# One normalisation in place of two ahead of layer 1's queries, and broadcast rows spread by TensorE

## The chip, the cores and the metric

The kernel runs on one core of a Trainium2 chip. The time is the device time of one execution in microseconds; the median of several executions is compared. Everything is float32 but the key mask. Engines: PE (TensorE), DVE (VectorE), ACT (ScalarE), POOL (GpSimd), SP (SyncE, which here only issues DMAs).

## What is computed

A two-layer perceiver over 8 sequences of 32 tokens, width 128, with a context of 8 x 512 rows. `_layernorm` has no scale or shift; `layer_norm` inside the second cross attention has both.

```python
x = x + L0_xattn(_layernorm(x), ctx, ctx)        # 16 heads of 8
x = x + L0_attn(_layernorm(x))                   # differential attention, causal, lambda per head
x = x + L0_ffn(_layernorm(x))                    # 8 experts, top 2, and a shared one
x = x + L1_xattn(ctx, _layernorm(x), mask)       # normalises its latents once more, 16 heads of 64
x = x + L1_attn(_layernorm(x))                   # low-rank, with running sums
x = x + L1_ffn(_layernorm(x))                    # 8 experts of 512, top 2

# inside L0_attn
lam = exp(sum(q1 * k1)) - exp(sum(q2 * k2)) + 0.8
# inside L1_xattn: latents is already _layernorm(x)
def layer_norm(t, gamma, beta):
    return (t - mean(t)) * rsqrt(var(t) + 1e-5) * gamma + beta
ln = layer_norm(latents, g_latent, b_latent)
q = ln @ Wq                                      # and ln is appended to the keys and values
```

The first normalisation leaves mean 0 and variance v/(v + eps). The second therefore divides by the root of v/(v + eps) + eps, and both together divide x - mean by the root of v (1 + eps) + eps squared, where v is x's variance.

## The kernel before

The 256 tokens are two tiles of 128 (`t` = 0, 1; four sequences each). All loops are unrolled, and each engine runs a list of named blocks in an order that is written out by hand: `PE_ORDER`, `ACT_ORDER`, `DVE_ORDER`, `POOL_ORDER` (lines 42 to 133). A block such as `p0T.3.2` calls the function of that name on each engine that has a part in it. Blocks that copy out of PSUM stand in ACT's or in DVE's list, not in both. `FIRST` and `CHAIN` are only assertions on these orders.

PE writes its results to a ring of seven PSUM banks in the order of its blocks; a block may use a bank once the block seven places before it has been copied out (`wait_bank_free`, `wait_copied`). The engines therefore cannot run far apart.

The blocks that matter here, in the order of the data:

- SP issues nearly all loads in one queue (lines 459 to 522): x, three weights, `ctx` 0 to 3, then eight rows broadcast to all 128 partitions (`bc`, `gb`, `alpha`; semaphore `bc_loaded`), `ctx` 4 and 5, `w2`, `ctx` 6 and 7, the expert weights, small rows, layer 0's self attention with four broadcast lambda rows (`self_loaded`), ten `lin` loads, the mask, layer 1's weights. ACT issues only the three rows of `b0_loaded`.
- `start`: weights transposed, x normalised, queries. `prep.b.k`: context of sequence b transposed (k = 0), keys (1), values (2). `cstat.b` (DVE) and `cnorm.b.k` (POOL): statistics and normalisation of the context for layer 1, with scale and shift from `bc`. `heads_q` makes the blocks of queries that `scores0` needs.
- `scores0.b.g`, `p0T.b.c`, `av0.b.c`: layer 0's cross attention; `heads0`, `out0` close it for a tile.
- For each tile then a chain of steps: `ln.1`, `xT.1`, `dproj`, `dval`, `dscore`, `dsoft`, `dprob`, `daT`, `dpv`, `drms`, `doT`, `dout` (differential attention, with lambda from `lam_dots` and `lam_end`), `ln.2`, `xT.2`, `gate0`, `best0`, `hid0`, `act0`, `y0` (experts), `ln.3`, `ln.4`, `lat`, `q1`, `qk`, and layer 1's `lat1`, `scores1`, `p1T`, `av1` and so on.
- `weight.*.e`: transposes of a weight on PE with a copy to SBUF, which have no place in the chain and fill PE's waits. `m12`, `wkT`, `g` are products or transposes for layer 1.

In `ln.k` (lines 866 to 871 and 1052) DVE takes the statistics and adds eps, and POOL raises to the power -1/2 (line 550). `xT` and `lat` then subtract and multiply. `ln.4` first writes the normalised x to `xln` and takes its statistics again; `lat` normalises `xln` a second time. The waits on `ln_var` and `ln_rstd` count these steps for each tile.

## Time and profile before

| | us |
|---|---|
| median of three runs | 309.01 (305.81 to 309.65) |
| the profiled execution | 304.84 |
| its span, first to last instruction | 302.6 |
| PE busy | 271.6 (90%) |
| DVE busy | 209.7 (69%) |
| ACT busy | 137.3 (45%) |
| POOL busy | 97.2 (32%) |
| mean granted PE clock | 0.966 |

A window view gives for a stretch how long each engine was busy and in how many instructions, and the clock that PE was granted as a share of full speed. A timeline line is one group of like instructions: its start, how long it lasted, what it wrote and read, and in brackets how long the engine had idled before it and for whom. A DMA line ends with the time from the issue to the landing. All times come from one execution, the one of 304.84 us.

### The profile page before, as it was taken

What the parts mean: (1) busy time and instruction counts of PE and PEld (TensorE: products, weight loads), DVE (VectorE), ACT (ScalarE), POOL (GpSimd) and SP (SyncE); (2) the same over time, 40 slices, a digit from 0 to 9 for tenths busy, and PEclk for the clock granted to TensorE, in tenths of its full rate; (3) what the DMA queues carried; (4) which work ended last, traced back from release to release, by engine and by line L of the source; (5) the groups of instructions that cost most, each with busy time, mean ns of one, the idle gap of its engine ahead of it and who ended that gap; (6) DMA issues with size and microseconds to landing.
All of it is one profiled execution on the core that took longest, in us unless ns stands there. A gap on an engine that the chain in (4) does not pass through costs nothing.

```text
span 302.6 us, 5885 instructions
## 1 busy us (share of the span) xinstructions
PE 271.6 (90%) x2036; PEld 197.7 (65%) x2036; DVE 209.7 (69%) x626; ACT 137.3 (45%) x358; POOL 97.2 (32%) x164
## 2 busy tenths in 40 slices
...
GB/s 188 90 348 233 124 325 177 70 71 0 143 37 0 37 3 0 1 2 0 2 0 0 3 0 3 0 1 2 0 2 0 0 0 2 1 2 1 11 0 9
DMA packets 16796, 14.30 MB, mean 47 GB/s; under 512 B 2344, under 2 KB 14336, under 8 KB 16640
## 3 DMA queue, kind: packets, MB, share of 16 engines
...
q10 hardware_dynamic: 6, 0.00, 0.0%
HBM read 13.81 MB, written 0.13 MB: 46 GB/s over the span
## 4 chain that ended last, share of the span: by engine, by line
PE 60%; DVE 22%; issue 6%; DMA 3%; ACT 3%; SPq 3%; POOL 2%; POOLq 0%; DVEq 0%; ACTq 0%
PE banks L1272 47%; PE banks L1277 14%; DMA w12T<-in_L_ffn_sw 3%; SPq L460 3%; DVE nmax L983 3%; ACT big L719 2%; DVE stats L866 1%; DVE pT L861 1%; POOL small L550 1%; DVE tmp L1187 1%; DVE x_sb L1176 1%; POOL rstd L550 1%; DVE tmp L1197 1%; DVE kblk L1043 1%; ACT k0T L664 1%
## 5 line engine op out<-in xcount | busy, mean ns | idle before, releaser
L1277 PE MATMUL banks<-ident,big 128*128 128x128 f32 (+1 forms) x288 | 40.5, 275 | 0.0
L1277 PEld LDWEIGHTS banks<-ident,big 128*128 128x128 f32 (+1 forms) x288 | 32.4, 138 | 9.7 <-issue 7.7
L550 POOL TENSOR_TENSOR rstd<-rstd,minus_half 128x1 f32<-128x1 f32 (+2 forms) x21 | 15.6, 745 | 72.0 <-DVE rstd L871 59.9
L719 ACT ACTIVATE big<-big,nmax 128x544 f32<-128x544 f32 x32 | 23.9, 748 | 29.6 <-DVE nmax L1002 29.4
L629 POOL TENSOR_SCALAR big<-big,rinv 128x544 f32<-128x544 f32 x32 | 22.8, 732 | 40.9 <-DVE rinv L978 40.8
L664 ACT ACTIVATE pT<-banks 128x512 f32<-128x512 f32 (+2 forms) x43 | 24.0, 577 | 17.3 <-PE banks L1277 13.2
L1272 PE MATMUL banks<-pT,ctx_sb 128*128 128x512 f32 x64 | 31.6, 593 | 0.0
L719 ACT ACTIVATE big<-banks,nmax 128x512 f32<-128x512 f32 x32 | 21.7, 690 | 21.6 <-DVE nmax L983 21.5
L1002 DVE CUSTOM_DVE_ANT_0 big<-banks,negmask,nlat 128x512 f32<-128x512 f32 x32 | 23.8, 747 | 8.1 <-PE banks L1272 7.4
L861 DVE COPY pT<-banks 128x512 f32<-128x512 f32 (+1 forms) x31 | 20.8, 683 | 6.0 <-PE banks L1277 3.1
L983 DVE TENSOR_REDUCE nmax<-banks 128x1 f32<-128x512 f32 x32 | 19.9, 681 | 3.5 <-PE banks L1272 3.5
L1272 PE MATMUL banks<-xT,w13T 128*128 128x128 f32 x144 | 18.9, 280 | 1.5 <-DVE tmp L1189 0.9
L1272 PEld LDWEIGHTS banks<-xT,w13T 128*128 128x128 f32 x144 | 17.1, 192 | 2.9 <-DVE tmp L1189 1.9
L1272 PE MATMUL banks<-w12T,hid 128*128 128x128 f32 x128 | 17.0, 278 | 0.5 <-DVE hid L1244 0.3
L1272 PE MATMUL banks<-k0T,qblk 32*128 32x512 f32 x64 | 16.2, 669 | 1.1 <-ACT big L719 1.1
L1272 PEld LDWEIGHTS banks<-w12T,hid 128*128 128x128 f32 x128 | 15.4, 192 | 2.5 <-ACT hid L834 1.0
L1272 PE MATMUL banks<-xT,w11T 128*128 128x128 f32 x128 | 17.0, 278 | 0.0
L1272 PEld LDWEIGHTS banks<-xT,w11T 128*128 128x128 f32 x128 | 15.5, 192 | 2.3 <-issue 2.0
L834 ACT ACTIVATE hid<-banks,cols 128x128 f32<-128x128 f32 x40 | 11.5, 368 | 11.5 <-PE banks L1272 11.5
L1272 PE MATMUL banks<-ctxT,k0T 128*128 128x512 f32 x32 | 15.6, 601 | 0.0
L1272 PE MATMUL banks<-ctxT,wraw 128*128 128x512 f32 x32 | 15.6, 595 | 0.0
L550 POOL TENSOR_TENSOR small<-small,minus_half 128x16 f32<-128x16 f32 x2 | 5.8, 2908 | 29.4 <-DVE small L1133 29.4
...
## 6 DMA issues: line engine op xcount, KB each, us to landing
...
```

What stands on the lines that cost most here:

```text
L460: sp.dma_start(dst, src).then_inc(loaded, 16)
L550: return nc.gpsimd.tensor_tensor(dst, src, minus_half[:, 0:src.shape[1]], ALU.pow)
L629: nc.gpsimd.tensor_scalar(t, t, rinv[:, k:k + 1], 1.0, ALU.mult, ALU.mult).then_inc(p_ready, 1)
L664: copied(nc.scalar.activation(dst, src, ACT.Copy), key)
L719: return nc.scalar.activation(dst, src, ACT.Exp, bias=nmax[:, k:k + 1], scale=scale, accum_out=rsum[:, k:k + 1])
L834: ins = nc.scalar.activation(hid[:, e % 2, k, :], bank(key)[:, P * k:P * k + P], ACT.Relu, bias=cols[:, 22 + KH * e + k:23 + KH * e + k])
L861: copied(nc.vector.tensor_copy(dst, src), key)
L866: ins = nc.vector.bn_stats(stats[:, at + i, :], src)
L983: nc.vector.tensor_reduce(nmax[:, k:k + 1], bank(("scores0", b, g)), AX, ALU.max, negate=True).then_inc(s_max, 1)
L1002: copied(nc.vector.tensor_tensor_reduce(out=big[:, (b % 2) * G + g, 0:S], in0=bank(key), in1=negmask[:, b, :], scale=-1.0, scalar=nlat[:, ...
L1272: return nc.tensor.matmul(dst, lhsT, rhs, start=start, stop=stop, tile_position=at)
L1277: return nc.tensor.transpose(dst, src, ident[0:k, 0:k])
```

## The change

- Loads: the eight broadcast rows leave SP's queue. ACT issues them ahead of its first block, as rows on one partition. The four lambda rows stay in SP's queue, also on one partition.
- New blocks `bcast.0` and `bcast.1`: PE multiplies the single row by a column of ones (512 columns, then 256 and 9), and ACT and DVE copy the result to a tile `bcast`, whose views are `bc`, `gb` and `alpha`. Those who waited for `bc_loaded` wait for one of the two copies.
- Lambda is computed on one partition; a new block `lam_rows` spreads it on PE and DVE.
- `ln.4` is gone for both tiles: `ln.3` forms v (1 + eps) + eps squared, and `lat` normalises `x_sb` once.
- All four order tables are new. Marks of what moved: PE runs `bcast.0` in place of `w2T.0` and `w2T.1` after `prep.1.0`, and `m12.0` as its 28th block in place of its 56th; DVE gets `daT.0` from ACT and runs `dval.1` ahead of `y0.0.8`; ACT runs `dsoft.1.0` ahead of `q1.0.0`.

```diff
 PE_ORDER = """
...
-start prep.0.0 prep.0.1 prep.0.2 prep.1.0 weight.w2T.0 weight.w2T.1 prep.1.1 scores0.0.0 scores0.0.1 scores0.0.2
+start prep.0.0 prep.0.1 prep.0.2 prep.1.0 bcast.0 prep.1.1 prep.1.2 prep.2.0 scores0.0.0 scores0.0.1 scores0.0.2
+weight.w2T.0 scores0.0.3 scores0.1.0 scores0.1.1 scores0.1.2 bcast.1 weight.w13T.0 weight.w13T.1 scores0.1.3
+prep.2.1 prep.2.2 p0T.0.0 weight.w13T.2 prep.3.0 p0T.0.1 weight.m12.0 p0T.0.2 weight.w13T.3 prep.3.1 prep.3.2
...
+dval.1 y0.0.7 y0.0.8 dscore.1 lat.0 q1.0.0 q1.0.1 qk.0.0 qk.0.1 qk.0.2 qk.0.3 lat1.0 scores1.0.0 scores1.0.1
...
 ACT_ORDER = """
+loads start prep.0.0 prep.0.1 prep.1.0 prep.2.0 prep.1.1 bcast.0 scores0.0.0 scores0.0.1 scores0.0.2 scores0.0.3
...
+lat.0 dsoft.1.0 q1.0.0 q1.0.1 qk.0.1 qk.0.0 qk.0.2 qk.0.3 dsoft.1.1 scores1.0.0 scores1.0.1 scores1.0.2 scores1.0.3
...
 DVE_ORDER = """
+start cstat.0 cstat.1 cstat.2 cstat.3 cstat.4 prep.0.2 cstat.5 heads_q.0 prep.1.2 scores0.0.0 heads_q.1 scores0.0.1
...
+weight.woT.0 scores0.6.1 scores0.6.2 scores0.6.3 prep.7.2 dproj.0 dval.0 dsoft.0.0 dsoft.0.1 lam_rows dprob.0.0
+dprob.0.1 weight.g.0 scores0.7.0 scores0.7.1 scores0.7.2 daT.0 scores0.7.3 drms.0 weight.w12T.3 weight.w12T.4
...
+act0.0.1 hid0.0.3 act0.0.2 hid0.0.4 out0.1 y0.0.0 act0.0.3 hid0.0.5 y0.0.1 ln.1.1 act0.0.4 y0.0.2 xT.1.1 act0.0.5
+hid0.0.6 hid0.0.7 act0.0.6 y0.0.3 hid0.0.8 y0.0.4 act0.0.7 act0.0.8 y0.0.5 y0.0.6 dproj.1 y0.0.7 dval.1 y0.0.8
+ln.3.0 lat.0 dsoft.1.0 dsoft.1.1 dprob.1.0 dprob.1.1 lat1.0 scores1.0.0 scores1.0.1 scores1.0.2 scores1.0.3 lat1.1
...
 POOL_ORDER = """
+start cnorm.0.0 cnorm.0.1 cnorm.0.2 consts cnorm.1.0 cnorm.1.1 cnorm.1.2 cnorm.2.0 cnorm.2.1 cnorm.2.2 cnorm.3.0
+cnorm.3.1 cnorm.3.2 cnorm.4.0 cnorm.4.1 mask.0 cnorm.4.2 cnorm.5.0 bias cnorm.5.1 cnorm.5.2 cnorm.6.0 cnorm.6.1
+mask.1 mask.2 mask.3 ln.1.0 cnorm.6.2 drms.0 ln.2.0 cnorm.7.0 hid0.0.0 hid0.0.1 hid0.0.2 hid0.0.3 hid0.0.4 ln.1.1
...
 # SP
                 load_ctx(b)
-            for i, n in enumerate(("L0_xattn_bo", "L1_xattn_bout", "L1_xattn_g_media", "L1_xattn_b_media",
-                                   "L1_xattn_g_latent", "L1_xattn_b_latent")):
-                load(bc[:, i, :], d[n].partition_broadcast(P), bc_loaded)
-            load(gb[:], d["L0_ffn_gate_b"].partition_broadcast(P), bc_loaded)
-            load(alpha[:], d["L1_attn_alpha"].partition_broadcast(P), bc_loaded)
...
-                load(lam_in[:, i, :, :], d["L0_attn_lambda_" + n].partition_broadcast(P), self_loaded)
+                load(lam_in[:, i, :, :], d["L0_attn_lambda_" + n].rearrange("(o h) e -> o h e", o=1), self_loaded)
 # POOL
             def bias():
-                pool.wait_ge(bc_loaded, 16 * 8)
+                wait_copied(pool, ("bcast", 0))
...
             def ln(k, t):
-                pool.wait_ge(ln_var[t], k)
+                pool.wait_ge(ln_var[t], LN_NTH[k])
...
                 if k == 0:
-                    if b == 0:
-                        pool.wait_ge(bc_loaded, 16 * 8)
...
                 if k == 1:
+                    if b == 0:
+                        wait_copied(pool, ("bcast", 0))
 # ACT
             def loads():
...
+                for k, n in enumerate(("L0_xattn_bo", "L1_xattn_bout", "L1_xattn_g_media", "L1_xattn_b_media",
+                                       "L1_xattn_g_latent", "L1_xattn_b_latent")):
+                    load(one_row[:, k, :], d[n].rearrange("(o n) -> o n", o=1), bc_loaded)
+                load(one_row2[:, 0:E], d["L0_ffn_gate_b"].rearrange("(o n) -> o n", o=1), bc_loaded)
+                load(one_row2[:, E:], d["L1_attn_alpha"].rearrange("(o n) -> o n", o=1), bc_loaded)
...
+            def bcast_(k):
+                n = min(512, 6 * D + E + 1 - 512 * k)
+                copy_job(("bcast", k), bcast[:, 512 * k:512 * k + n], bank(("bcast", k))[:, 0:n])
 # DVE
-            def variance(srcs, at):
+            def variance(srcs, at, twice=False):
...
+                dst, var = rstd[:, at:at + len(srcs)], mv[:, at:at + len(srcs), 1]
+                if twice:
+                    return nc.vector.tensor_scalar(dst, var, 1.0 + LN_EPS, LN_EPS * LN_EPS, ALU.mult, ALU.add)
+                return nc.vector.tensor_scalar(dst, var, LN_EPS, None, ALU.add)
...
             def ln(k, t):
-                src = x_sb[:, t, :] if k != 4 else xln[:, t, :]
-                if k == 4:
-                    dve.wait_ge(ln_rstd[t], 3)
-                    step(normalised(xln[:, t, :], x_sb[:, t, :], 34 + t))
-                variance([src], 34 + t).then_inc(ln_var[t], 1)
+                variance([x_sb[:, t, :]], 34 + t, k == 3).then_inc(ln_var[t], 1)
...
+            def lam_rows():
+                copy_job(("lam_rows",), lam[:, 1, :], bank(("lam_rows",))[:, 0:16])
+                wait_copied(dve, ("lam_rows",))
...
             def lat_(t):
-                dve.wait_ge(ln_rstd[t], 4)
-                step(normalised(lat[:, t, :], xln[:, t, :], 34 + t))
+                dve.wait_ge(ln_rstd[t], LN_NTH[3])
+                wait_copied(dve, ("bcast", 1))
+                step(normalised(lat[:, t, :], x_sb[:, t, :], 34 + t))
 # PE
+            def bcast_(k):
+                key = ("bcast", k)
+                pe.wait_ge(bc_loaded, 16 * 8)
+                wait_bank_free(pe, key)
+                src = one_row.rearrange("o k n -> o (k n)")[:, 512 * k:min(512 * k + 512, 6 * D)]
+                ins = mm(bank(key)[:, 0:src.shape[1]], ident[0:1, 0:1].to_broadcast([1, P]), src)
+                if k:
+                    ins = mm(bank(key)[:, 2 * D:2 * D + E + 1], ident[0:1, 0:1].to_broadcast([1, P]), one_row2)
+                filled(ins, key)
```

## Rows read from the trace of the kernel before

**Rows 1.** The page's busy times of the engines, with share and instructions.
```profile
PE 271.6 (90%) x2036; PEld 197.7 (65%) x2036; DVE 209.7 (69%) x626; ACT 137.3 (45%) x358; POOL 97.2 (32%) x164
```
**Rows 2.** Windows by stage: length, busy (instructions) by engine, PE clock, DMA share, GB/s.
```profile
0.00:14.00 14.00, 8.46 (x26) 5.55 (x26) 7.43 (x49) 3.92 (x8) 1.95 (x12) 1.00 0.48 133
14.00:20.00 6.00, 0.03 (x1) 0.06 (x1) 2.74 (x12) 0.56 (x1) 3.13 (x7) 0.80 0.99 321
20.00:25.00 5.00, 5.00 (x16) 2.55 (x16) 2.16 (x4) 0.00 (x0) 4.38 (x14) 0.56 1.10 349
25.00:90.00 65.00, 61.36 (x606) 45.63 (x604) 53.75 (x124) 39.03 (x98) 38.16 (x59) 1.00 0.42 125
90.00:150.00 60.00, 47.72 (x444) 37.73 (x445) 49.12 (x140) 25.95 (x69) 15.08 (x23) 0.89 0.02 6
150.00:302.60 152.60, 149.00 (x950) 106.20 (x948) 94.54 (x300) 67.83 (x184) 34.53 (x52) 1.00 0.01 2
```
**Rows 3.** Timeline of PE at the start: start, length, instruction, idle before.
```profile
11.16 1.91 PE L1272 MATMUL banks<-w0T,ctxT 128*128 128x128 f32 x8
...
19.97 1.94 PE L1277 MATMUL banks<-ident,w12T 128*128 128x128 f32 x8 [6.04 <-DMA w12T<-in_L_ffn_sw]
...
23.55 1.56 PE L1272 MATMUL banks<-k0T,qblk 32*128 32x512 f32 x6
...
31.46 1.05 PE L1272 MATMUL banks<-w0T,ctxT 128*128 128x128 f32 x8
```
**Rows 4.** DMA issues: size, and us from issue to landing.
```profile
w12T<-in_L_ffn_sw SPq DMA_DIRECT2D x1, 64.0 KB, 9.4
...
alpha<-in_L_attn_alpha SPq DMA_DIRECT2D x1, 0.5 KB, 8.6
...
uu<-in_L_attn_U_t SPq DMA_DIRECT2D x1, 16.0 KB, 3.2
```
**Rows 5.** Windows around the broadcast loads; columns as in the stages above.
```profile
2.00:8.00 6.00, 3.22 (x11) 2.15 (x12) 4.02 (x23) 2.30 (x5) 0.92 (x2) 1.00 0.82 255
8.00:14.00 6.00, 5.24 (x17) 3.41 (x15) 3.40 (x26) 1.50 (x4) 0.00 (x0) 1.00 0.29 53
14.00:25.00 11.00, 5.03 (x16) 2.62 (x16) 4.89 (x15) 0.56 (x1) 7.51 (x20) 0.69 1.04 334
```
**Rows 6.** Timeline: issues on ACT's and SP's queues, and ACT's first copy.
```profile
1.33 0.21 ACTq L667 DMA_DIRECT2D w12T<-in_L_xattn_bk  x1
...
5.17 0.49 ACT L664 ACTIVATE w0T<-banks 128x384 f32<-128x384 f32 x1 [2.02 <-PE banks L1277]
...
7.47 0.43 SPq L460 DMA_DIRECT2D gb<-in_L_ffn_gate_b  x1
...
7.95 0.43 SPq L460 DMA_DIRECT2D alpha<-in_L_attn_alpha  x1
...
34.08 0.43 SPq L460 DMA_DIRECT2D uu<-in_L_attn_U_t  x1
```
**Rows 7.** Chain of waits, one piece: two instructions, one 128x512 product.
```profile
225.17 0.86 PE banks L1272 x2
```
**Rows 8.** Timeline of POOL at the first tile's first normalisation.
```profile
79.06 1.54 POOL L550 TENSOR_TENSOR rstd<-rstd,minus_half 128x1 f32<-128x1 f32 x2 [8.09 <-DVE rstd L871]
```
**Rows 9.** Timeline of DVE, tile 0, between `y0.0.8` and layer 1's queries.
```profile
136.17 0.34 DVE L874 TENSOR_SCALAR xln<-x_sb,mv,rstd 128x128 f32<-128x128 f32 x1 [0.72 <-POOL rstd L550]
...
137.90 0.35 DVE L874 TENSOR_SCALAR lat<-xln,mv,rstd 128x128 f32<-128x128 f32 x1 [0.66 <-POOL rstd L550]
...
138.82 1.28 DVE L1092 TENSOR_TENSOR vblk<-banks,maskv 128x512 f32<-128x512 f32 x2
```
**Rows 10.** Timeline at `daT.0`, and PE's window (busy, clock, DMA) behind it.
```profile
96.72 1.12 PE L1277 MATMUL banks<-ident,kblk 128*128 128x128 f32 x4 [1.46 <-DVE kblk L1126]
...
98.04 0.59 ACT L664 ACTIVATE kblk<-banks 128x512 f32<-128x512 f32 x1
...
96.50:102.50 6.00, 5.78 (x58) 0.50 0.01 3
```

More of the change, by code:

```diff
@@ L32 @@
 LN_EPS = 1e-5
+LN_NTH = {1: 1, 2: 2, 3: 3, 5: 4, 6: 5}
 RING = 7
@@ L53 @@
-weight.w11T.7 weight.w12T.0 prep.7.1 out0.0 av0.4.0 av0.4.1 p0T.4.3 prep.7.2 weight.w12T.1 xT.1.0 scores0.6.0
-scores0.6.1 scores0.6.2 scores0.6.3 dproj.0 dval.0 weight.w12T.2 p0T.5.0 dscore.0 p0T.5.1 p0T.5.2 p0T.5.3 p0T.6.0
-av0.4.2 av0.4.3 av0.5.0 scores0.7.0 scores0.7.1 scores0.7.2 av0.5.1 av0.5.2 p0T.6.1 p0T.6.2 daT.0 scores0.7.3 dpv.0
-av0.5.3 av0.6.0 weight.w12T.3 p0T.6.3 weight.w12T.4 av0.6.1 av0.6.2 av0.6.3 p0T.7.0 doT.0 p0T.7.1 weight.w12T.5
-dout.0 p0T.7.2 xnT.0 av0.7.0 av0.7.1 sums0.1 xT.2.0 p0T.7.3 gate0.0 hid0.0.0 hid0.0.1 hid0.0.2 spread0.1 hid0.0.3
@@ new lines @@
+p0T.2.2 weight.w11T.4 p0T.2.3 prep.6.1 av0.2.0 p0T.3.0 av0.2.1 p0T.3.1 weight.w11T.5 prep.6.2 av0.2.2 av0.2.3
+p0T.3.2 prep.7.0 p0T.3.3 scores0.4.0 scores0.4.1 scores0.4.2 scores0.4.3 scores0.5.0 av0.3.0 av0.3.1 sums0.0
+scores0.5.1 scores0.5.2 scores0.5.3 spread0.0 weight.w11T.6 av0.3.2 av0.3.3 p0T.4.0 p0T.4.1 p0T.4.2 weight.w13T.8
+weight.w11T.7 prep.7.1 weight.w12T.0 out0.0 p0T.4.3 weight.woT.0 weight.w2T.2 av0.4.0 av0.4.1 scores0.6.0
+scores0.6.1 prep.7.2 xT.1.0 scores0.6.2 scores0.6.3 dproj.0 dval.0 weight.w12T.1 dscore.0 p0T.5.0 p0T.5.1 lam_rows
@@ L76 @@
+gate1.1 hid1.1.0 hid1.1.1 hid1.1.2 y1.1.0 y1.1.1 hid1.1.3 hid1.1.4 y1.1.2 hid1.1.5 y1.1.3 y1.1.4 hid1.1.6 hid1.1.7
+y1.1.5 cwT1.1 y1.1.6 y1.1.7 b1.1
 """
 ACT_ORDER = """
-loads start prep.0.0 prep.0.2 prep.1.0 scores0.0.0 scores0.0.1 scores0.0.2 scores0.0.3 prep.2.0 scores0.1.0
-scores0.1.1 weight.w13T.0 scores0.1.2 scores0.1.3 prep.2.2 p0T.0.0 weight.w13T.1 rows prep.3.1 prep.3.2 p0T.0.3
-prep.4.0 weight.w13T.3 weight.w13T.5 p0T.1.1 weight.w13T.4 weight.wkT.1 p0T.1.3 weight.w11T.0 weight.w13T.7 prep.5.0
@@ L98 @@
+scores1.6.3 p1T.5.4 scores1.7.0 xT.6.0 scores1.7.1 p1T.6.1 scores1.7.2 p1T.6.3 yT.5 scores1.7.3 hid1.0.1 hid1.0.0
+gate1.0 p1T.7.0 hid1.0.2 yT.6 p1T.7.3 cwT1.0 yT.7 hid1.0.3 hid1.0.4 xT.5.1 hid1.0.6 hid1.0.7 xT.6.1 gate1.1 hid1.1.1
+cwT1.1
 """
 DVE_ORDER = """
[L100 to L102 removed]
```

187 lines of the change are left out of this document (93 added, 94 removed).

## The prediction

> **What bounds the kernel now.** I read the page's busy times first: the span is 302.6 us and TensorE (PE) is busy for 271.6 us of it [rows 1]. The windows by stage then say where PE's 31.0 us of idle time lie [rows 2]: 14.00 - 8.46 = 5.5 us in the first 14 us, 6.0 us between 14 and 20, nothing between 20 and 25, 3.6 us up to 90, 12.3 us between 90 and 150, and 3.6 us in the last 152.6. So there are three regimes. Up to 20 us PE waits for data. From 25 to 90 and from 150 on PE's own stream sets the time, and what DVE, ACT or POOL save there is hidden. Between 90 and 150 PE idles because the first token tile's dependent steps pass through DVE (49.1 of 60 us busy) while little other PE work is at hand.
>
> PE's idle time at 14 to 20 is one wait: the transposes of `w2raw` start at 19.97 us, after 6.04 us of idling on the transfer of `L0_ffn_sw2` [rows 3]. That 64 KB transfer took 9.4 us from issue to landing [rows 4]. The DMA windows show why: between 8 and 14 us the engines moved 53 GB/s, against 255 before and 334 after [rows 5]. What is in the queue then are the broadcast rows; the last, `alpha`, four bytes to each of 128 partitions, took 8.6 us [rows 4]. What SP issues behind them waits, `ctx` 4 and 5 and `w2` included.
>
> **The broadcast rows.** Eight loads leave SP's queue. Each took 0.43 us there, 0.48 with the gap [rows 6], so SP is 3.8 us earlier for all that follows. The four lambda loads stay, as one-row loads. Without the hole the data that PE waited for (x, three weights, six `ctx` chunks, `w2`, `sw2`: 0.13 + 0.19 + 1.57 + 0.59 = 2.5 MB) pass at 334 GB/s [rows 5] in 7.4 us from about 3 us on, so `sw2` lands at 11 to 13 us, before PE has finished the block ahead of it (it has no work left at 14 [rows 2]). The new PE order also puts `bcast.0`, `prep.1.1`, `prep.1.2` and `prep.2.0` ahead of `w2T.0`. I take the whole stall as gone: -6.0 us. The bounds are -6.0 and, if only the issue time comes off, -3.8. Next in line is `scores0.0.0`, whose queries stand on DVE behind `cstat.4` and `cstat.5`; these wait for the same transfers, and DVE, busy for 7.43 of the first 14 us [rows 2], has room. I take them ready near 16, and PE at the scores near 17 in place of 23.55 [rows 3].
>
> The clock goes with the stall. In 20 to 25 us PE is granted 0.56 of its clock [rows 2], mostly the lower level of 1.2 GHz, after 6 us of idling. Five microseconds of work at 0.56 are 2.8 at full clock, a loss of 2.2. The work before 14 us is as slow: eight matmuls take 1.91 us at 11.16 and 1.05 us at 31.46 [rows 3]. Some of that slow work will go on after 14 us, 0.3 us of loss, so I take -1.9, with the bounds 0 (slow until 25 all the same) and -2.2. By the Trainium skill ("TensorE: Matmul & The Clock Gate", Part 1) the default state is throttled and activity releases it. These durations agree with that, while the granted-clock column of the first 14 us says 1.00; by the column alone nothing slow would be carried past 14 us and the term would be -2.2.
>
> Added: eight one-row loads on ACT's queue ahead of its first copy. A one-row load there costs 0.21 us, SP's broadcast ones 0.43 [rows 6]; eight are 1.7 to 3.8 us. ACT idled 2.02 us before its first copy at 5.17 [rows 6], so 0 to 1.8 us come through, and without the stall the start is on the path. I take +0.3, near ACT's own row. Added on PE: a 128x512 product costs 0.86 us [rows 7]; `bcast.0` is one, `bcast.1` half of one and a short one, `lam_rows` a short one: 0.86 + 0.43 + 0.3 = +1.6 us (bounds 1.3 and, at the lower clock, 2.6). PE's stream is the bound, so it is paid in full. The two copies lie beside PE's work. For lambda's steps on one partition I take the times of before.
>
> POOL, which waited for the same loads, gains little: `cnorm.0.1` now waits for the copy of `bcast.0`, which stands on ACT behind `prep.2.0` and `prep.1.1`, near 18 us. PE's tile chain comes about 7 us earlier; POOL had idled 8.09 us before the first `ln` at 79.06 [rows 8]. `cnorm.6.0` and `cnorm.6.1` now stand ahead of that `ln` too, but POOL's wait for the mask's transfer goes, since the masks come later in its order. Cost 0, with a cover of a few us; beyond it every microsecond of POOL delays `xT.1.0`.
>
> **The two normalisations made one.** From the start of the first normalise at 136.17 to that of the second at 137.90 are 1.73 us: normalise, statistics, aggregate, eps, POOL's power [rows 9]. On tile 0 PE stands behind it. On tile 1, after 150 us, PE hardly idles [rows 2], so nothing is gained. But the new DVE order puts `dval.1` ahead of `y0.0.8`, where it stood behind `lat.0`: 1.28 us [rows 9] now on this chain, partly in time that DVE would have idled. And ACT does `dsoft.1.0` before `q1.0.0`, which may hold `qk.0.0` for up to 1 us. I take -0.9; bounds -1.9 and +0.8.
>
> **Orders between 85 and 150.** PE idled 1.46 us until 96.72 for `daT.0`, and then ran six microseconds at 0.50 of its clock, a loss of 3.0 [rows 10]. The new PE order has `w12T.2`, `g.0` and `p0T.5.0` behind `dscore.0` and `scores0.7.3` ahead of `daT.0`, so there is some 2 us more to do in the gap; but the copy of `daT.0` goes from ACT (0.59 us at 98.04 [rows 10]) to DVE behind three score maxima, and `lam_rows` adds a short copy and its wait on DVE. I take about a third of 1.5 + 3.0: -1.4; bounds +0.5 and -4.5. After 150 us some 20 copies change between ACT and DVE under PE's stream: 0, and up to +1 in the last stage, where DVE now makes seven of tile 1's eight hidden tiles beside the gate.
>
> **Late loads.** `weight.m12.0` moves far ahead. It needs all ten `lin` loads; the last is issued at 34.08 [rows 6] and lands 3.2 us later [rows 4], at 37.3. In the hole 0.32 MB moved where 334 GB/s would have moved 2.0 [rows 5]: 5.0 us; 0.39 MB are not loaded at all: 1.2 us; the lambda loads save up to 0.8. So it lands near 30.3, and PE is there near 30. I take +0.3, bounds 0 and 3.
>
> **Sum.** -6.0 - 1.9 + 0.3 + 1.6 - 0.9 - 1.4 + 0.3 = -8.0 us on a span of 302.6, so 294.6; with the 2.2 us around the span (the execution took 304.84) 296.8. The median of the runs is 309.0, 4.2 above this execution, so 301.0.
>
> **The rivals.** (1) The wait moves: PE is not fed faster, because the data follow no faster than SP issues them, or because PE then meets `lin`, `wkv` or a late copy. For: the near tie at `m12.0`. Against: the hole. Then the stall loses 3.8, the clock half of its 1.9, and order and late loads give nothing: -3.8 - 0.9 + 0.3 + 1.6 - 0.9 = -3.7, so 305.3. The Trainium skill ("Trainium Kernel Development and Optimization", Key Constraints) speaks for this one: transfers of several queues run on the same 16 DMA engines and interleave, and a second queue only saves issue time. No row of before shows two busy queues at once. (2) The gap at 92 to 97 closes and the clock holds. The mean clock of 0.89 in 90 to 150 [rows 2] is a loss of 6.6 us, 3.0 of it at 96.5. With the remaining 3.1 of the 4.5 above and 1.4 of the other 3.6: -12.5, so 296.5. For: more filler. Against: DVE holds that chain and its work hardly shrinks. (3) Slower: the pieces moved ahead in DVE's queue (`dval.1`, `daT.0` behind the maxima, `lam_rows`) lengthen tile 0's chain between 75 and 150; PE idles in pieces and falls to the lower clock each time, at 3.0 us for a drop like that at 96.5. It decides once chain and drops cost over 8 us; three drops more with 1.5 us of idling each are 13.5, so 309.0 + 5.5 = 314.5. Against: 37 pieces leave DVE for ACT as about 37 come, and `ln.4` goes. (4) Nothing changes, 309: the merge and the loads are both hidden. Against: 6 us of idle PE name the transfer.
>
> **How the numbers follow.** The forecast has 0.50 (298 to 304), rival 1 0.25, rival 2 0.15, rivals 3 and 4 0.05 each. The range must reach to rivals 1 and 2: 296.5 to 306.0. Faster by over 2% is under 302.8 (2% is about what a measurement of this kernel can tell from no change): 0.40 of the forecast, rival 2 and 0.03 of rival 1, 0.58. Slower by over 2% is rival 3, 0.05. The rest, 0.37, is the same.
>
> **What would show it.** In the changed profile: DMA above 250 GB/s in 8 to 14 us; no PE wait of over 1 us on a DMA after 5 us; the first scores near 17; the granted clock near 1.00 in 20 to 25; the first `w0T` copy by 5.6; one POOL power between `y0.0.8` and `lat.0`; PE's idle time in the 60 us before the second layer's stream at 10 to 12 us. A PE wait for `lowr` or `uu` near 30, or slow stretches in 75 to 150 that are new, would prove me wrong.

## The result: under 1% faster, and the profile after

The changed kernel takes 305.8 us (median of 20 executions, 301.3 to 307.5). The kernel before, timed beside it in 20, takes 306.5. The ratio is 0.993 (95% interval 0.990 to 0.996); like every ratio below it counts only executions within 1.5% of their kernel's fastest, which here leaves out ten of the changed kernel's twenty, all near 307. So the gain is about 2 us among the better executions and 0.7 us between the medians of all, where 8 were forecast. Timed once more, beside the last experiments, the ratio was 0.996 (0.991 to 1.000). The three runs shown before the change had a median of 309.0; twenty give 306.5, so the forecast's last step, from the profiled execution to the median, was 2.5 us too high by itself. As a ratio the forecast was 0.974.

The profiled execution took 301.29 us, the lowest of the twenty, with a span of 299.2: 3.4 us less than before. The page's busy times:

```profile
PE 272.4 (91%) x2044; PEld 198.4 (66%) x2044; DVE 209.6 (70%) x623; ACT 137.7 (46%) x356; POOL 96.0 (32%) x162
```

The windows by stage (columns as in [rows 2]), then those that answer to [rows 5]:

```profile
0.00:14.00 14.00, 8.56 (x28) 5.51 (x28) 9.78 (x62) 4.52 (x8) 4.89 (x18) 1.00 0.84 263
14.00:20.00 6.00, 5.25 (x33) 3.00 (x32) 4.21 (x14) 2.48 (x6) 1.25 (x1) 1.00 0.96 301
20.00:25.00 5.00, 4.56 (x23) 2.50 (x19) 5.00 (x10) 4.60 (x14) 4.43 (x12) 1.00 0.52 152
25.00:90.00 65.00, 60.14 (x596) 43.63 (x594) 50.09 (x108) 39.65 (x94) 39.56 (x62) 1.00 0.34 104
90.00:150.00 60.00, 48.69 (x444) 39.65 (x440) 46.52 (x137) 25.83 (x72) 10.46 (x19) 0.89 0.02 6
150.00:299.20 149.20, 145.15 (x934) 104.07 (x932) 94.05 (x296) 60.63 (x168) 35.41 (x52) 1.00 0.01 2
...
8.00:14.00 6.00, 5.31 (x19) 3.34 (x17) 5.75 (x39) 2.08 (x4) 2.24 (x6) 1.00 1.06 342
```

Up to 25 us all is as forecast. The hole of 53 GB/s is gone (342), PE is busy for 5.25 us of the six in which it had idled, and the granted clock in 20 to 25 is 1.00 in place of 0.56. From 25 us on nothing is gained: 4.9 us of idle PE up to 90 where before had 3.6, 11.3 up to 150 (12.3), and again a mean clock of 0.89 in that stage. The mean hides a change: the clock was at half in four stretches (94 to 98, 115 to 119, 125 to 129, 135 to 139 us), where before it was in three (96 to 103, 130 to 134, 140 to 144). The windows of 110 to 120 and 120 to 130 us, before and then after, have the two that are new:

```profile
110.00:120.00 10.00, 9.38 (x86) 8.08 (x84) 8.35 (x30) 5.98 (x21) 0.99 (x3) 1.00 0.01 2
120.00:130.00 10.00, 6.74 (x47) 5.68 (x47) 9.26 (x36) 5.04 (x17) 3.66 (x8) 1.00 0.00 1
...
110.00:120.00 10.00, 8.97 (x61) 8.36 (x60) 9.04 (x31) 4.61 (x17) 1.39 (x4) 0.83 0.00 0
120.00:130.00 10.00, 8.05 (x47) 7.18 (x46) 8.08 (x29) 4.76 (x14) 1.83 (x5) 0.83 0.01 2
```

The timeline of PE, where [rows 3] was before, and further on its waits:

```profile
12.81 0.60 PE L1300 MATMUL banks<-ident,ctx_sb 128*128 128x128 f32 x4
13.34 1.12 PE L1295 MATMUL banks<-tmp,ident 1*128 1x512 f32 x2
...
16.77 1.14 PE L1295 MATMUL banks<-k0T,qblk 32*128 32x512 f32 x6
...
28.30 0.63 PE L1295 MATMUL banks<-lowr,w12T 128*128 128x64 f32 x4 [0.70 <-DMA uu<-in_L_attn_U_t]
...
34.42 0.83 PE L1300 MATMUL banks<-ident,w12T 54*128 54x54 f32 x4 [0.98 <-DVE m L874]
...
92.72 0.63 PE L1300 MATMUL banks<-ident,kblk 128*128 128x128 f32 x4 [2.28 <-DVE gl L874]
...
134.81 0.33 PE L1300 MATMUL banks<-ident,lat 128*128 128x128 f32 x1 [2.60 <-DVE lat L1233]
```

The scores start at 16.77 in place of 23.55, 6.8 us earlier. The transposition of `lat` of tile 0 starts at 134.81 in place of 138.96, only 4.2 earlier although a normalisation was taken out ahead of it. To see where the lead goes, follow tile 0 by POOL's powers, one for each normalisation: they stand in both traces and depend on all that comes before. First the kernel before ([rows 8] has `ln.1.0`, at 79.06; here `drms.0`, `ln.2.0`, `ln.3.0`, and PE at `lat.0`), then the changed kernel:

```profile
102.11 2.90 POOL L550 TENSOR_TENSOR small<-small,minus_half 128x16 f32<-128x16 f32 x1 [19.36 <-DVE small L1133]
...
108.48 0.56 POOL L550 TENSOR_TENSOR rstd<-rstd,minus_half 128x1 f32<-128x1 f32 x1 [2.23 <-DVE rstd L871]
...
135.59 0.54 POOL L550 TENSOR_TENSOR rstd<-rstd,minus_half 128x1 f32<-128x1 f32 x1 [0.59 <-DVE rstd L871]
...
138.96 0.33 PE L1277 MATMUL banks<-ident,lat 128*128 128x128 f32 x1 [2.12 <-DVE lat L1210]
```

```profile
73.36 0.56 POOL L554 TENSOR_TENSOR rstd<-rstd,minus_half 128x1 f32<-128x1 f32 x1 [8.43 <-DVE rstd L888]
73.89 1.27 POOL L618 TENSOR_TENSOR ctx_sb<-ctx_sb,bcast 128x512 f32<-128x512 f32 x1
...
97.30 2.91 POOL L554 TENSOR_TENSOR small<-small,minus_half 128x16 f32<-128x16 f32 x1 [22.14 <-DVE small L1154]
...
103.55 0.55 POOL L554 TENSOR_TENSOR rstd<-rstd,minus_half 128x1 f32<-128x1 f32 x1 [3.34 <-DVE rstd L888]
...
133.16 0.56 POOL L554 TENSOR_TENSOR rstd<-rstd,minus_half 128x1 f32<-128x1 f32 x1 [7.13 <-DVE rstd L887]
```

Differences of such starts, in us, for these two and for the experiments below that have a row in the argument:

| kernel | start to `ln.1.0` | to `drms.0` | to `ln.2.0` | to `ln.3.0` | to PE's `lat.0` | to the end |
|---|---|---|---|---|---|---|
| before | 79.06 | 23.05 | 6.37 | 27.11 | 3.37 | 163.6 |
| after | 73.36 | 23.94 | 6.25 | 29.61 | 1.65 | 164.4 |
| loads_only | 74.04 | 23.10 | 6.38 | 27.11 | 3.36 | 163.9 |
| merge_only | 80.86 | 23.02 | 6.38 | 26.67 | 1.66 | 164.4 |
| old_orders | 74.78 | 23.09 | 6.38 | 26.68 | 1.65 | 166.1 |
| dval_back | 79.09 | 23.93 | 6.25 | 27.62 | 1.64 | 163.2 |
| mended | 76.63 | 23.98 | 6.25 | 27.61 | 1.69 | 164.8 |
| pool_back | 73.03 | 23.16 | 6.53 | 29.56 | 1.65 | 164.4 |
| pool_dval_back | 74.91 | 22.96 | 6.25 | 26.61 | 1.65 | 164.3 |

The start gives 5.7 us. The stage up to `drms.0` gives 0.9 back, the one up to `ln.3.0` 2.5, the merged normalisation brings 1.7, and the last stretch costs 0.8: -3.4 in all, with 0.1 gained up to `ln.2.0`. The columns in the middle hardly depend on when a kernel arrives (`old_orders` and `merge_only` agree within 0.1 us, 6 us apart), so differences well over 0.5 us in them show what an order costs, unless a long slow stretch of the clock falls in: in one more profile of the changed kernel the stage to `drms.0` took 25.6 us, with the clock at half from 81 to 84 and from 98 us on. The first and the last column move with the clock.

The profile after is a lucky one. Four more of the changed kernel (below, 302.3 to 304.4 us) have the first column at 74.8 to 75.0 and PE's `lat.0` at 135.8 to 137.7, a lead of 1.3 to 3.2 us in place of 4.2. In three of them the clock is at half for 3 to 4 us from 24 us on, in the fourth from 64 to 70. Of the kernel before there is one profile.

### The profile page after: what moved, and what is told of

Same layout as the page of the kernel before. It is cut to its first block, busy times and chain, and to the rows that moved or that the text cites. A ratio compares the mean times of both kernels' runs of the same rounds, so it can differ in the third digit from the quotient of the medians.

```text
span 299.2 us, 5899 instructions
## 1 busy us (share of the span) xinstructions
PE 272.4 (91%) x2044; PEld 198.4 (66%) x2044; DVE 209.6 (70%) x623; ACT 137.7 (46%) x356; POOL 96.0 (32%) x162
## 3 DMA queue, kind: packets, MB, share of 16 engines
q1 hardware_dynamic: 15042, 13.28, 14.3%
## 4 chain that ended last, share of the span: by engine, by line
PE 67%; DVE 14%; SPq 8%; issue 5%; ACT 3%; POOL 1%; DMA 1%; DVEq 0%; ACTq 0%
PE banks L1295 53%; PE banks L1300 14%; SPq L469 8%; ACT big L732 1%; DVE nmax L1004 1%; DVE x_sb L1198 1%; DVE tmp L1209 1%; DVE tmp L1219 1%; DVE pT L874 1%; ACT k0T L668 1%; POOL rstd L554 1%; DVE tmp L1211 1%; DMA uu<-in_L_attn_U_t 1%; DVE sc L1125 1%; DVE tmp L1213 0%
## 5 line engine op out<-in xcount | busy, mean ns | idle before, releaser
L668 ACT ACTIVATE pT<-banks 128x512 f32<-128x512 f32 (+2 forms) x46 | 25.9, 582 | 23.2 <-PE banks L1300 21.0
L554 POOL TENSOR_TENSOR rstd<-rstd,minus_half 128x1 f32<-128x1 f32 (+2 forms) x19 | 14.5, 764 | 60.3 <-DVE rstd L888 46.6
L874 DVE COPY pT<-banks 128x512 f32<-128x512 f32 (+1 forms) x28 | 19.3, 688 | 7.7 <-PE banks L1300 7.6
L1295 PE MATMUL banks<-xT,w13T 128*128 128x128 f32 x144 | 19.9, 291 | 0.0
L1295 PEld LDWEIGHTS banks<-xT,w13T 128*128 128x128 f32 x144 | 18.5, 205 | 1.0 <-issue 0.8
L1295 PE MATMUL banks<-k0T,qblk 32*128 32x512 f32 x64 | 15.4, 634 | 2.0 <-ACT pT L668 1.2
L1295 PE MATMUL banks<-xT,w11T 128*128 128x128 f32 x128 | 16.3, 277 | 0.0
L1295 PEld LDWEIGHTS banks<-pT,ctx_sb 128*128 128x128 f32 x64 | 10.8, 191 | 7.2 <-issue 7.2
L1295 PE MATMUL banks<-ctxT,wraw 128*128 128x512 f32 x32 | 15.0, 595 | 0.0
```

Source lines behind the costliest of these rows:

```text
L554: return nc.gpsimd.tensor_tensor(dst, src, minus_half[:, 0:src.shape[1]], ALU.pow)
L668: copied(nc.scalar.activation(dst, src, ACT.Copy), key)
L874: copied(nc.vector.tensor_copy(dst, src), key)
L1295: return nc.tensor.matmul(dst, lhsT, rhs, start=start, stop=stop, tile_position=at)
```

## Experiments

Before each the expectation as it was written. Ratios are to the kernel before, timed beside it. "The old orders" are the tables of before, less `ln.4` where the normalisations are merged, with `bcast.0` behind `prep.1.0`, `bcast.1` ahead of `w13T.0` and `lam_rows` behind `p0T.5.1`.

### One part alone, and the new orders undone

`loads_only` is the changed kernel with the old orders and both normalisations:

```diff
-                variance([x_sb[:, t, :]], 34 + t, k == 3).then_inc(ln_var[t], 1)
+                src = x_sb[:, t, :] if k != 4 else xln[:, t, :]
+                if k == 4:
+                    dve.wait_ge(ln_rstd[t], 3)
+                    step(normalised(xln[:, t, :], x_sb[:, t, :], 34 + t))
+                variance([src], 34 + t).then_inc(ln_var[t], 1)
```

> The kernel before with the rows' part of the change alone: ACT loads the eight rows, PE spreads them (bcast.0 behind prep.1.0, bcast.1 ahead of w13T.0, lam_rows behind p0T.5.1), the second normalisation stays, and the old order tables stay otherwise. Theory A, the early gain is real and the new order tables give a part of it back: -6.0 for the stall, -1.0 for the clock, +1.9 for the added work, so about -5 us: 301.5 where before has 306.5. Theory B, whatever comes early is given back later, because the part up to 150 us is held by something that the transfers do not touch: -2 us or less, 304.5 or more.

`old_orders` is the changed kernel with only its tables replaced:

```diff
-start prep.0.0 prep.0.1 prep.0.2 prep.1.0 bcast.0 prep.1.1 prep.1.2 prep.2.0 scores0.0.0
+start prep.0.0 prep.0.1 prep.0.2 prep.1.0 bcast.0 weight.w2T.0 weight.w2T.1 prep.1.1 scores0.0.0
...
```

> All of the change but the new order tables: the rows and the one normalisation, with the old orders, less ln.4 and plus the three new blocks at the places of the run above. Theory A: the sum of the two parts without any loss from orders, -5 and -1.7, about 300 us, clearly faster than the changed kernel. Theory B: 303 to 305, no better than the changed kernel. If the new orders had been worth something, this kernel would be slower than the changed one.

`merge_only` is the kernel before with the same formula in `ln.3`:

```diff
-y0.0.8 ln.3.0 ln.4.0 lat.0 dval.1
+y0.0.8 ln.3.0 lat.0 dval.1
...
```

> The kernel before with the one normalisation alone; loads and orders stay, but for the ln.4 blocks. Both theories: the 1.7 us between the two normalisations of tile 0 come off the chain that PE waits for at lat.0, tile 1 gives nothing: -1.7 us, about 304.8. If a slower stretch of the clock or the wait for latT takes its place: 0.

`dval_back` moves three entries of the changed kernel back:

```diff
 # PE
-dval.1 y0.0.7 y0.0.8 dscore.1 lat.0
+y0.0.7 y0.0.8 dval.1 dscore.1 lat.0
 # DVE
-dval.1 y0.0.8 ln.3.0 lat.0
+y0.0.8 ln.3.0 lat.0 dval.1
 # ACT
-lat.0 dsoft.1.0 q1.0.0
+lat.0 q1.0.0 dsoft.1.0
```

> The changed kernel with dval.1 behind lat.0 on DVE (behind y0.0.8 on PE) and dsoft.1.0 behind q1.0.0 on ACT, as before the change. Theory A: dval.1 costs its 1.3 us on the way to lat.0, so this is 1.0 to 1.5 us faster than the changed kernel, about 304.5. Theory B: the same as the changed kernel, 305.8, within 0.3.

| kernel | median us | before | ratio (95%) |
|---|---|---|---|
| loads_only | 300.4 | 307.9 | 0.980 (0.973 to 0.987) |
| old_orders | 301.3 | 307.9 | 0.979 (0.972 to 0.986) |
| merge_only | 302.7 | 307.9 | 0.985 (0.979 to 0.991) |
| dval_back | 303.0 | 307.9 | 0.983 (0.975 to 0.990) |

Theory B falls: either part alone is clearly faster than before, and each has a lower ratio than the changed kernel, which holds both (`merge_only` only just: 0.979 to 0.991 beside 0.990 to 0.996). What the change lost it lost in its tables. In the table of stages `loads_only` keeps its 5.0 us from the first column to PE's `lat.0`, and `merge_only` has its 1.7 us at the merge, within 0.02 what [rows 9] gave. `dval_back` takes 2.0 us off the stage ahead of `ln.3.0` (29.61 to 27.62), more than the 1.3 of `dval.1`'s two instructions; the three moved entries were not taken apart. The stage is 29.2 to 29.6 us in all five profiles of the changed kernel, and 27.6 in `mended` too, which holds the same move. DVE's timeline of the changed kernel shows the two on the chain:

```profile
130.80 1.29 DVE L1113 TENSOR_TENSOR vblk<-banks,maskv 128x512 f32<-128x512 f32 x2
132.00 0.34 DVE L1198 SCALAR_TENSOR_TENSOR x_sb<-banks,cw,x_sb 128x128 f32<-128x128 f32 x1
132.38 0.29 DVE L880 BATCH_NORM_STATS2 stats<-x_sb 128x6 f32<-128x128 f32 x1
```

The two parts don't add in the medians (-2.0%, -1.5%, together -2.1%). In the profiles they nearly do up to `lat.0` (-5.0, and -6.4 together); `old_orders` then has a slow stretch of the clock after 140 us, and its last column is 2.2 us longer than that of `loads_only`. And `merge_only` gained 4.6 us (2.8 to 6.4) where its chain got 1.7 shorter. The mean granted clock of its executions was 0.949 to 0.983, that of before 0.939 to 0.967. That fewer slow stretches make the rest goes with this, but no run isolates it.

### Was the place of the rows enough?

`rows_later` is the kernel before with the eight broadcast loads moved behind `sw2` in SP's queue:

```diff
             for b in range(4):
                 load_ctx(b)
-            for i, n in enumerate(("L0_xattn_bo", "L1_xattn_bout", "L1_xattn_g_media", "L1_xattn_b_media",
...
-            load(alpha[:], d["L1_attn_alpha"].partition_broadcast(P), bc_loaded)
             load_ctx(4)
             load_ctx(5)
             load(w2raw[:, 0:E, :], d["L0_ffn_w2"].rearrange("e d f -> d e f"), exp0_w2_loaded)
             load(w2raw[:, E, :], d["L0_ffn_sw2"], exp0_w2_loaded)
+            for i, n in enumerate(("L0_xattn_bo", "L1_xattn_bout", "L1_xattn_g_media", "L1_xattn_b_media",
...
+            load(alpha[:], d["L1_attn_alpha"].partition_broadcast(P), bc_loaded)
```

> The kernel before with one edit: SP issues the eight broadcast rows behind ctx 4 and 5, w2 and sw2 in place of ahead of them. Nothing is spread by PE. If PE's stall of 6.0 us is the hole that these rows make ahead of sw2: PE starts the transposes of w2 by 15 us, and the time falls by 3 to 6 us, as much as by taking the rows out or less where POOL, which waits for them, or ctx 6 and 7 now come late. If the data come no faster for it (SP's issue time is what counts): -0 to -3.8 us at the start, and no gain in the end.

Measured: 304.3 us beside 305.8, ratio 0.995 (0.992 to 0.999). PE's timeline:

```profile
13.93 1.73 PE L1277 MATMUL banks<-ident,w12T 128*128 128x128 f32 x8
...
16.45 1.13 PE L1272 MATMUL banks<-k0T,qblk 32*128 32x512 f32 x6
...
41.26 1.09 PE L1277 MATMUL banks<-ident,wkv 128*128 128x128 f32 x4 [4.39 <-DMA wkv<-in_L_xattn_Wkv]
```

and the two windows around that wait:

```profile
35.00:40.00 5.00, 1.87 (x17) 1.68 (x15) 2.46 (x12) 0.60 (x1) 2.68 (x4) 0.92 0.91 319
40.00:45.00 5.00, 3.74 (x34) 2.84 (x35) 2.30 (x6) 1.08 (x2) 4.73 (x8) 0.50 1.15 315
```

The stall of 6.0 us is gone, and the scores start at 16.45, but the gain is 1.5 us and not the 3 to 6 expected. At 41 PE waits 4.39 us for the 1 MB of `wkv`, and the clock is at half for 5 us behind it. The wait had only moved, as rival 1 has it. The landing of `wkv` says why: 42.6 us before, 41.1 in `rows_later`, 34.6 in the changed kernel and 34.3 in `loads_only`. So it isn't the place of the rows that counted: with the rows loaded as single rows this transfer lands 8 us earlier, with the rows only moved back 1.5. Whether it is their time with the DMA engines or that of their issues was not taken apart.

### The clock at the start

The profile of `dval_back` (303.80 us) has the first column of the table at 79.09, though up to there it is the changed kernel. Its PE timeline, and its window of 14 to 20 us:

```profile
13.84 2.07 PE L1292 MATMUL banks<-tmp,ident 1*128 1x512 f32 x2
15.84 2.08 PE L1292 MATMUL banks<-ctxT,w0T 128*128 128x512 f32 x2
17.71 1.92 PE L1292 MATMUL banks<-w0T,ctxT 128*128 128x128 f32 x8
...
20.41 1.71 PE L1292 MATMUL banks<-k0T,qblk 32*128 32x512 f32 x6
```

```profile
14.00:20.00 6.00, 6.00 (x15) 3.46 (x16) 1.85 (x11) 0.55 (x1) 0.00 (x0) 1.00 1.08 336
```

Every matmul up to about 21 us takes about twice its full-speed time (the last line above starts slow and ends fast, 1.71 us where full speed is 1.14), 15 are done in a window in which the changed kernel's profile has 33, and the scores start 3.6 us later. The column of the granted clock says 1.00 all the same. So the same opening can have its clock up at 12.8 or only near 21 us. The executions, as time and mean granted clock:

```
after_timed  302.16 0.977  302.81 0.972  302.92 0.972  303.06 0.972  303.06 0.972
             305.11 0.966  305.22 0.961  305.39 0.961  305.44 0.961
             306.65 0.978  306.73 0.978  307.06 0.972
dval_back    299.47 0.983  301.66 0.977  302.29 0.966  303.74 0.983  303.80 0.983  304.13 0.983
after_warm   301.45 0.977  301.49 0.977  303.49 0.972  303.95 0.966  303.97 0.966  304.25 0.966
             305.33 0.961  305.42 0.961  305.89 0.961  305.89 0.966  306.52 0.955
```

Three executions of the changed kernel have a high clock by the column (0.972 and 0.978) and are 4 us slower than others with such figures, as are three of `dval_back`, one of which is the profile above. More profiles of the changed kernel itself should show it. First `after_again`, the same kernel:

> The changed kernel once more, for a second profile. Theory C: where its clock rises at the start differs from execution to execution. In the profile already shown it rose at 12.8 us; in the profile of dval_back, the same kernel up to there, the eight matmuls at 17.7 us still took 1.92 us and the clock rose near 20.4. An execution near 307 should show the late rise and PE at the first scores near 20.4 in place of 16.8, 4 us later; one near 302 should show the early rise. Against theory C: an execution near 307 with the rise at 12.8 and the time lost elsewhere.

then twice more:

> The changed kernel, one more profile. Theory C: if this execution is near 307, PE's eight matmuls after 17 us still take 1.9 us and the scores start near 20.4; if it is below 304, the clock rises by 14.

> The changed kernel, one more profile, as after_look2: near 307 with a late rise of the clock, or below 304 with an early one. An execution near 307 with an early rise refutes theory C.

and once with rounds:

> The changed kernel again, timed beside the next one and with a profile. Theory C: two groups again, near 303 and near 307, with a median ratio to before of 0.99. If the group near 307 was one of the chip it ran on and not of the kernel, all lie between 301 and 305 and the ratio is 0.985 or less.

These executions took 302.75, 302.29, 304.44 and 302.81 us, and in all four the clock was up between 12.7 and 14.3; the one of 304.44 had two slow stretches that the others lack (64 to 70 and 81 to 84 us). None near 307 was profiled, so the late rise is not shown in this kernel itself. The executions timed in `after_timed` (302.2 to 307.1, median 305.2 beside 306.6), on another chip than the three before it, show the groups again: near 303, near 305.3 and three near 307.

The test from the other side gives PE work in the 2.7 us in which it waits for the first weights:

```diff
             def start():
                 pe.wait_ge(ident_ready, 1)
+                for i in range(10):
+                    mm(acc[:, 0:P], ident[:], ident[:])
                 pe.wait_ge(w0_loaded, 48)
```

> The changed kernel with ten 128x128 matmuls of the identity on PE between the ready identity (about 1.5 us) and the first weights (4.3 us), into a bank that nothing reads; about 2.7 us of work in idle time. Theory C: the clock rises earlier and in every execution by 12 us, the executions near 307 go, and the median falls from 305.8 to 301 to 303. If the late rise is not the cause of the executions near 307: the same two groups, median 305.8, or slower by the matmuls that reach past 4.3 us.

> The same ten matmuls in the kernel with all of the change but the old order tables. Theory C: no execution near 305, median 297 to 300, against 301.3 without them. If the new orders cost nothing: the same time as the changed kernel with the ten matmuls.

`after_warm`: 304.3 beside 305.8, ratio 0.993 (0.989 to 0.997), no better as a ratio than without. `old_warm`: 297.3, ratio 0.973 (0.968 to 0.978). PE in the profile of `after_warm`:

```profile
1.57 4.63 PE L1292 MATMUL banks<-ident 128*128 128x128 f32 x20 [1.57 <-POOL ident L560]
...
8.13 0.70 PE L1292 MATMUL banks<-xT,w0T 128*128 128x256 f32 x2 [0.47 <-ACT xT L665]
...
28.56 0.63 PE L1292 MATMUL banks<-lowr,w12T 128*128 128x64 f32 x4 [1.92 <-DMA uu<-in_L_attn_U_t]
```

With ten matmuls the clock is up by 8 us, and no two executions with one clock figure are more than 2 us apart any more (list above): half of theory C's forecast, whose median of 301 to 303 was missed. But the fastest executions are as fast as before: the matmuls run 1.7 us past the first weights, and PE then only waits longer at `m12.0` for the `lin` loads, 1.92 us in place of 0.70. With the old orders, where `m12.0` stands later, PE does not wait there, and the ratio goes from 0.979 to 0.973 with the same ten matmuls, about 2 us; but the intervals (0.972 to 0.986, 0.968 to 0.978) overlap, so that this is a gain is likely and not shown.

Six matmuls in place of ten, with two more differences to read off:

> The kernel with all of the change but the old orders, and six matmuls in place of ten at the start. As with ten, 297.3, or 0.5 to 1.0 us faster because the first weights are transposed at 4.3 in place of 5.5 us: 296.5. If six don't raise the clock before 12 us in every execution: 298 to 300, two groups again.

> The same six matmuls in the kernel with the rows' part alone (two normalisations, old orders). It differs from old_warm6 only by the merged normalisation, with the clock at the start out of the way: if the merge gives its 1.7 us here too, this kernel is 1.7 us slower than old_warm6. If it is hidden once the rows come early, as 300.35 without and 301.3 with it (without the matmuls) suggest: the same time.

`old_warm6` 298.4 (0.974, 0.968 to 0.981), `loads_warm6` 302.7 (0.987, 0.981 to 0.993), beside 306.9. Six do not do it reliably. In the profile of `old_warm6` the clock stays up; in that of `loads_warm6` it is up for the matmuls of 5.4 to 7.6 us and down again from 8.3 to 11.7. The two kernels differ by the merge, and by 1.7 us in the trace at `lat.0` (131.75 and 130.09), which is what the merge was expected to give; the 4.3 us between their medians are more than the chain explains, as in `merge_only`. In the two profiles 2.2 us more lie behind `lat.0`, with the granted clock from 130 to 140 and from 140 to 150 us at 0.66 and 0.66 in `loads_warm6` and at 0.89 and 0.77 in `old_warm6`.

### The second place in the orders

`mended` adds to `dval_back` what I took for the cause of the 0.9 us ahead of `drms.0`, and moves `m12.0` back:

```diff
 # DVE
-scores0.7.2 daT.0 scores0.7.3
+scores0.7.2 scores0.7.3
 # ACT
-scores0.7.0 scores0.7.1
+scores0.7.0 daT.0 scores0.7.1
 # PE and DVE
+weight.m12.0 scores0.2.0
```

> The changed kernel with dval.1 and dsoft.1.0 back as in dval_back, the copy of daT.0 back on ACT behind scores0.7.0, and m12.0 back ahead of scores0.2.0 on PE and DVE. Theory A, the new orders lengthened the first tile's chain at two places: from the power of ln.1.0 to that of drms.0 23.1 us as before the change (23.9 in the changed kernel), from the power of ln.2.0 to that of ln.3.0 27.6 (29.6); with the waits at m12.0 (0.7 + 1.0 us) gone too about 3.5 us faster than the changed kernel, 302.3 where before has 306. If these places don't matter: 303 to 306, no better than dval_back.

> The run above with six 128x128 matmuls of the identity on PE ahead of the first weights. Ten took 4.6 us of PE at the start and ran 1.4 us past the weights; six should take 2.8 us and end by 4.4. Theory C (the clock's rise at the start, at 12.8 us or as late as 20.4, makes the slower executions): the slower group goes, median 299 to 301. If ten gained in the kernel with the old orders only because they are ten: nothing here.

302.7 (0.985, 0.977 to 0.992) and 301.5 (0.984, 0.976 to 0.991) beside 306.9. The first expectation was right on the stage to `ln.3.0` (27.61) and wrong on `drms.0`: 23.98 us, no less, so the copy of `daT.0` costs nothing there. What the place of `m12.0` is worth stays open: PE's two waits there (0.70 and 0.98 us) are gone, but in this profile the clock is at half from 65 to 72 us, and `ln.1.0` comes only at 76.63. The cause stands in the timelines of DVE and POOL at 74 us. DVE in the changed kernel, and in the kernel before:

```profile
73.96 1.28 DVE L891 TENSOR_SCALAR xln<-x_sb,mv,rstd 128x128 f32<-128x128 f32 x1 [0.68 <-POOL rstd L554]
```

```profile
79.66 0.35 DVE L874 TENSOR_SCALAR xln<-x_sb,mv,rstd 128x128 f32<-128x128 f32 x1
```

One and the same instruction takes 1.28 us in place of 0.35 (1.28 too in the profiles of `after_again`, `after_look2`, `dval_back` and `mended`). Beside it POOL runs `cnorm.6.2`, from 73.89 to 75.16 (the second row of POOL's fence above), which the new POOL order put right behind `ln.1.0`. `pool_back` moves only that:

```diff
-mask.1 mask.2 mask.3 ln.1.0 cnorm.6.2 drms.0
+mask.1 mask.2 mask.3 ln.1.0 drms.0 cnorm.6.2
```

> The changed kernel with one POOL block moved: cnorm.6.2 stands behind drms.0 in place of right behind ln.1.0. Theory D, POOL's addition of 128x512 (1.27 us) holds DVE's normalise of xT.1.0: the normalise takes 0.35 us in place of 1.28, PE's transpose of it follows the power of ln.1.0 by 1.0 us in place of 2.2, and the power of drms.0 by 23.0 in place of 23.9. The kernel gains 0.9 us, 304.9 where the changed one has 305.8. Against theory D: the normalise stays near 1.28 us with POOL idle beside it; then it waits for something else.

> pool_back and dval_back together. Both places are on the first tile's chain one behind the other, so they should add: from the power of ln.1.0 to that of ln.3.0 0.9 + 2.0 us less than in the changed kernel (59.8), so about 56.9; the time 303, between the changed kernel and the one with the old orders (301.3 to 297 with the matmuls at the start).

DVE in `pool_back`:

```profile
73.62 0.35 DVE L888 TENSOR_SCALAR xln<-x_sb,mv,rstd 128x128 f32<-128x128 f32 x1 [0.68 <-POOL rstd L551]
```

301.4 (0.985, 0.979 to 0.991) and 300.3 (0.981, 0.975 to 0.986) beside 305.3. The normalise is at 0.35 us, and `drms.0` follows after 23.16 and 22.96 us. One detail of the expectation was wrong: PE's transposition of `xT.1.0` still follows the power by 2.16 us, because PE has other blocks ahead of it; what the held DVE delayed were its own next instructions. The span of `pool_back` is 0.9 us under that of the changed kernel, as expected, but only in part for the reason expected: the stage to `drms.0` gives 0.8, that to `ln.2.0` takes 0.3 back, and 0.3 stand ahead of `ln.1.0`. Its median is 4.4 under, and of its six executions none was above 302.2. Six are few against the 10 of 20 that the changed kernel had above 306.5, so I count 0.5 to 0.8. Together the two moves take the stretch from `ln.1.0` to `ln.3.0` from 59.8 to 55.8 us (before: 56.5), over a microsecond more than their sum of 2.5. That excess goes with the clock: in this profile it stays up from 97 to 133 us, over the whole stage to `ln.3.0` (26.61). The same orders in `pool_dval_warm`, with the clock at half near 118 and near 128, have 27.74 there and 57.4 for the stretch, 2.4 under the changed kernel.

> The changed kernel with pool_back and dval_back and six matmuls of the identity at the start. If orders and start are the two losses, this reaches the kernels with the old orders and matmuls (297.3 and 298.4, ratios 0.973 and 0.974): 298, ratio 0.974. If the new orders have a third loss: 300 or more. The matmuls also bring PE earlier to m12.0, whose load does not come earlier; that wait, 0.7 us in the changed kernel and 1.9 with ten matmuls, may keep 1 us.

299.7 beside 306.6, ratio 0.980 (0.973 to 0.987): between the 298 and the 300 that the expectation told apart, and not clearly above the old orders' 0.973 (0.968 to 0.978). A third loss in the orders is neither shown nor excluded. In its profile the six matmuls did not raise the clock; it came up at 13.9.

The fastest version is `old_warm`: rows spread by PE, one normalisation, the old orders, ten matmuls of the identity at the start, 297.3 us and 2.7% under before. Its only addition to the computation is a product that nothing reads.

## Why the prediction was wrong, point by point

- **The number:** the median of 305.8 us lies inside 296.5 to 306.0, by 0.2 us. That is luck: the upper bound came from rival 1, whose mechanism is not what happened.
- **The stall and the rows, -6.0:** right, in place and size. DMA at 342 GB/s, scores at 16.77 (near 17 forecast), `w0T`'s copy at 5.53 (by 5.6), no PE wait over 1 us on a transfer. The terms that fall ahead of `ln.1.0` sum to -6.0 (stall, clock, ACT's issues, `bcast` at 1.3, late loads); the profile has -5.7, four more profiles -4.1 to -4.3, and `loads_only` -5.0. The added products were priced a little low: PE's next block starts 1.05 us behind `bcast.0` and 0.71 behind `bcast.1`, where 0.86 and 0.43 were taken.
- **The clock, -1.9:** right for the profiled execution, whose clock is up from 12.8 to 94 us. Wrong as a term for all: in three of four more profiles it fell again at 24 us. I bounded it by 0, "slow until 25 all the same", on the five microseconds of work that before had there. Once the stall is filled there is work between 14 and 20 too, and a late rise then costs 3.6 us by the start of the scores. `dval_back`'s profile shows it; for the changed kernel it is inferred from the executions near 307, none of which has a profile. By the Trainium skill ("TensorE: Matmul & The Clock Gate", Part 1) the throttled state is the default. These durations agree, while the granted-clock column says 1.00 throughout.
- **The two normalisations, -0.9:** the 1.73 us were exact (1.72 in the trace). What I set against them was too small: `dval.1` ahead of `y0.0.8`, with the two entries that moved with it, cost 2.0 us. I had named it, priced it at 1.28 and taken part of it as hidden. Net +0.3 in place of -0.9.
- **Orders between 85 and 150, -1.4:** this is the step that failed. I took the new orders for a gain on tile 0's chain, and they lengthened it. Between `ln.1.0` and `ln.3.0` the terms sum to -0.3 (orders -1.4, `dval.1` +0.8, `lam_rows` +0.3); measured are +3.3, and with the old orders alone put back (`old_orders`) the ratio is 0.979 in place of 0.993. I hoped for more filler at `daT.0`; PE idled 2.28 us there, where before it had 1.46, and its clock was at 0.83 between 90 and 100 us (0.81 before). What the tables did elsewhere I had not priced: +0.9 up to `drms.0`, and some 0.5 ahead of `ln.3.0` beside `dval.1`, whose cause no run isolates. My one sentence on POOL's new order looked for POOL's own lateness and gave it 0. It was not late; it held DVE. By the Trainium skill ("SBUF — State Buffer", Who interferes with whom) a GpSimd instruction and a DVE one in a two-port mode, which `tensor_scalar` can enter, exclude each other for a whole instruction. The trace agrees, though it doesn't show the mode: the normalise ends at 75.24, just behind POOL's end at 75.16.
- **Late loads, +0.3:** 0.70 us on the transfer at 28.30 and 0.98 on the copy behind it. This cap hides a better start (`after_warm`). Too small by up to 1.4, within its bounds.
- **After 150 us, 0:** +0.8, inside the "up to +1" named.
- **The rivals:** rival 1 is what `rows_later` did, not what the change did; rival 3's mechanism (pieces moved ahead in DVE's queue) is what took back some 2.5 of the 8 us, a fifth of the price I gave it. The slow stretches near 115 and 125 us are new, which the prediction had named as a sign against itself; since those of before were longer, the mean clock did not fall (0.89). On the span: forecast -8.0, measured -3.4. Of the 4.6 missing, 3.5 are missing between `ln.1.0` and `ln.3.0` (forecast -0.3, measured +3.3), 0.8 after `lat.0` and 0.3 ahead of `ln.1.0`. On the medians 2.8 more are missing, since the changed kernel's median lies 4.5 us above its profile and that of before 1.7; the forecast had 4.2 for both.
